# One rotation of three bank pairs for scores and maxima in a fused attention and mixture-of-experts layer

## What was changed

The scores' two tiles and the three single banks become three tiles of two banks, `pair0` to `pair2`, and one single bank `pk`. Scores and maxima take the three pairs in turn, in the order in which TensorE fills them, and each fill waits for the reader of the tile that it takes over. The steps of maxima are now two for each pair of blocks instead of four, each of two banks, read by VectorE in one instruction over 128x1024. The small steps all go through `pk`, each waiting for the reader of the step before it. The two sorts of step are counted by semaphores of their own, and the plan's times for a step of maxima are doubled.

```diff
@@ -599,7 +599,7 @@
 
 
 
-    AHEAD, NBUF, JT = 2, 3, 4
+    AHEAD, NPAIR, JT = 2, 3, 4
     KM = 3 * D
     XQ = P // 4
     NBLK = B * NB
@@ -623,7 +623,7 @@
         js = key_order(i)
         for at, j in enumerate(js):
             other = at and near(i, js[at - 1]) != near(i, j)
-            out += [("near" if near(i, j) else "far", n, j, x, None if at == 0 else x + 1 if other else 4) for x in range(4)]
+            out += [("near" if near(i, j) else "far", n, j, t, None if at == 0 else t + 1 if other else 2) for t in range(2)]
         return out
 
     def turn_steps(n):
@@ -648,13 +648,13 @@
 
 
     place_time = lambda i, j, part: 1.0 if part == 2 else 1.5 if near(i, j) else 0.45
-    step_time = {"near": 0.46, "far": 0.22, "turn": 0.44, "rows": 0.12, "norm": 0.44, "back": 0.22, "out": 0.43,
+    step_time = {"near": 0.94, "far": 0.44, "turn": 0.44, "rows": 0.12, "norm": 0.44, "back": 0.22, "out": 0.43,
                  "turn_h": 0.22, "logit": 0.9, "count": 0.3}
 
 
 
 
-    plan, number, turning = {}, 0, []
+    plan, counted, turning = {}, {"max": 0, "step": 0}, []
     for n in range(-AHEAD, NBLK + TAIL):
         maxima = max_steps(n + AHEAD) if n + AHEAD < NBLK else []
         places = [place_time(n % NB, j, part) for j in range(n % NB + 1) for part in range(3)] if 0 <= n < NBLK else [1.0]
@@ -674,19 +674,20 @@
                 place += 1
                 now += places[place]
             now += step_time[s[0]]
-            behind = None
+            sort = "max" if s[0] in ("near", "far") else "step"
+            number, behind = counted[sort], None
             if kind < 3:
                 behind = numbers[kind][-s[4]] if s[4] else None
                 numbers[kind].append(number)
             plan[n].append((number, behind, s[:4] if kind < 3 else s, place))
-            number += 1
+            counted[sort] += 1
         turning = [] if late or not maxima else turn_steps(n + AHEAD)
     last_max = {}
     for steps in plan.values():
         for m, _, s, _ in steps:
             if s[0] in ("near", "far"):
                 last_max[s[1]] = m
-    number_of = {s: m for steps in plan.values() for m, _, s, _ in steps}
+    number_of = {s: m for steps in plan.values() for m, _, s, _ in steps if s[0] not in ("near", "far")}
 
     def order(score=None, weigh=None, bank=None, step=None):
 
@@ -710,6 +711,17 @@
                     if at == place:
                         bank(number, behind, *s)
 
+
+    units, pair_of, held_by = [], {}, {}
+
+    def take(unit):
+
+        pair_of[unit] = len(units) % NPAIR
+        held_by[unit] = units[-NPAIR] if len(units) >= NPAIR else None
+        units.append(unit)
+    order(score=lambda n, j, k, t: take(("scores", t, k)),
+          bank=lambda number, behind, kind, *_: take(("maxima", number)) if kind in ("near", "far") else None)
+
     with memory as a:
         kn, vn, qs, qe, qz, qx = first.kn, first.vn, first.qs, first.qe, first.qz, first.qx
         kx = a.sb("kx", [P, AHEAD, HH, P], F16)
@@ -734,14 +746,15 @@
         top, topf = a.sb("top", [P, JT, 8]), a.sb("topf", [P, JT, 8])
         topi = a.sb("topi", [P, JT, 8], U32)
         sums, rsum = a.sb("sums", [P, JT]), a.sb("rsum", [P, JT])
-        ps = [a.ps(f"ps{t}", [P, 2, CH]) for t in range(2)]
+        pairs = [a.ps(f"pair{n}", [P, 2, CH]) for n in range(NPAIR)]
         po = a.ps("po", [P, 4, P])
-        pm = [a.ps(f"pm{n}", [P, CH]) for n in range(NBUF)]
+        pk = a.ps("pk", [P, CH])
         kv_in, qs_in, qe_in, spread = first.kv_in, first.qs_in, first.qe_in, first.spread
         made, cleared, weights, kx_in = a.sem("filled"), a.sem("cleared"), a.sem("weights"), a.sem("kx_in")
         m_out, m_in = a.sem("m_out"), a.sems("m_in", 2)
         s_full, p_done, pair_done = a.sems("s_full", 2), a.sems("p_done", 2), a.sems("pair_done", 2)
-        bank_full, bank_done, on_done = a.sem("bank_full"), a.sem("bank_done"), a.sem("on_done")
+        max_full, max_done = a.sem("max_full"), a.sem("max_done")
+        step_full, step_done, on_done = a.sem("step_full"), a.sem("step_done"), a.sem("on_done")
         x_in, x1_done, x1_out, xb_done = a.sems("x_in", 4), a.sem("x1_done"), a.sems("x1_out", 4), a.sem("xb_done")
         wo_in, wog_done, token_step, var_done, root_step, ln_done, h_step = (
             a.sem(n) for n in ("wo_in", "wog_done", "token_step", "var_done", "root_step", "ln_done", "h_step"))
@@ -752,10 +765,6 @@
 
         def pair_over(eng, k):
             eng.wait_ge(pair_done[k % 2], k // 2 + 1)
-
-        def bank_free(eng, number):
-            if number >= NBUF:
-                eng.wait_ge(bank_done, number - NBUF + 1)
 
         with nc.Block() as block:
 
@@ -940,40 +949,45 @@
                     ins.then_inc(token_step, 1)
                     dve.wait_ge(token_step, links[0])
 
+                def maxima(number, behind, kind, n, j, t):
+                    full = pairs[pair_of["maxima", number]]
+                    dve.wait_ge(max_full, number + 1)
+                    if kind == "near":
+                        held = acc[:, n % 2, :, 2 * t * XQ:(2 * t + 2) * XQ].rearrange("p h (x c) -> p x h c", c=XQ)
+                        got = full[:, :, :].rearrange("p x (h c) -> p x h c", c=XQ)
+                    else:
+                        held = acc[:, n % 2].rearrange("p (e h) c -> p h e c", e=2)[:, 4 * t:4 * t + 4]
+                        got = full[:, :, :].rearrange("p x (h e c) -> p (x h) e c", e=2, c=P)
+                    if behind is None:
+
+                        dve.tensor_scalar(held, got, LOWEST, None, ALU.max).then_inc(max_done, 1)
+                    else:
+                        dve.wait_ge(max_done, behind + 1)
+                        dve.tensor_tensor(held, got, held, ALU.max).then_inc(max_done, 1)
+
                 def bank(number, behind, kind, n, j=0, r=0):
-                    full = pm[number % NBUF]
-                    dve.wait_ge(bank_full, number + 1)
                     if kind in ("near", "far"):
-                        if kind == "near":
-                            held = acc[:, n % 2, :, r * XQ:(r + 1) * XQ]
-                            got = full[:, :].rearrange("p (h c) -> p h c", c=XQ)
-                        else:
-                            held = acc[:, n % 2].rearrange("p (e h) c -> p h e c", e=2)[:, 2 * r:2 * r + 2]
-                            got = full[:, :].rearrange("p (h e c) -> p h e c", e=2, c=P)
-                        if behind is None:
-
-                            dve.tensor_scalar(held, got, LOWEST, None, ALU.max).then_inc(bank_done, 1)
-                        else:
-                            dve.wait_ge(bank_done, behind + 1)
-                            dve.tensor_tensor(held, got, held, ALU.max).then_inc(bank_done, 1)
+                        return maxima(number, behind, kind, n, j, r)
+                    full = pk
+                    dve.wait_ge(step_full, number + 1)
...
@@ -1024,22 +1038,23 @@
                         return
                     pair_over(dve, k)
                     if n:
-                        dve.wait_ge(bank_full, number_of[("norm", n - 1)] + 1)
+                        dve.wait_ge(step_full, number_of[("norm", n - 1)] + 1)
                     dve.tensor_copy(on[:, :, :], po[:, :, :]).then_inc(on_done, 1)
                 order(bank=bank, weigh=weigh)
 
             @block.scalar
             def _(act):
                 def score(n, j, k, t):
+                    full = pairs[pair_of["scores", t, k]]
                     act.wait_ge(s_full[t], k + 1)
                     if k >= 2:
                         pair_over(act, k - 2)
                     if near(n % NB, j):
                         act.activation(pt[:, k % 2, :, t * 64:t * 64 + 64].rearrange("p h (x c) -> p x h c", x=2),
-                                       ps[t][:, :, :].rearrange("p x (h c) -> p x h c", c=XQ), ACT.Exp, scale=SCALE).then_inc(p_done[t], 1)
+                                       full[:, :, :].rearrange("p x (h c) -> p x h c", c=XQ), ACT.Exp, scale=SCALE).then_inc(p_done[t], 1)
                     else:
                         act.activation(pt[:, k % 2].rearrange("p (e h) c -> p e h c", e=2)[:, :, 4 * t:4 * t + 4],
-                                       ps[t][:, :, :].rearrange("p e (h c) -> p e h c", c=P), ACT.Exp, scale=SCALE).then_inc(p_done[t], 1)
+                                       full[:, :, :].rearrange("p e (h c) -> p e h c", c=P), ACT.Exp, scale=SCALE).then_inc(p_done[t], 1)
 
                 def step(n):
 
@@ -1051,6 +1066,16 @@
             @block.tensor
             def _(pe):
                 pe.wait_ge(made, 2)
+
+                def pair_free(unit):
+
+                    if held_by[unit]:
+                        what, *which = held_by[unit]
+                        if what == "scores":
+                            pe.wait_ge(p_done[which[0]], which[1] + 1)
+                        else:
+                            pe.wait_ge(max_done, which[0] + 1)
```

(73 more changed lines are left out.)

## The program it belongs to

```python
h = layernorm(x) * (1 + ca) + sa                      # modulated by c
q, k, v = split_heads(h @ Wq + bq), split_heads(h @ Wk + bk), split_heads(h @ Wv + bv)
scores = einsum('bhid,bhjd->bhij', q, k)
rel_idx = clip(j - i + P - 1, 0, P - 1)
bias = take_along_axis(einsum('bhid,pd->bhip', q, rel_key), rel_idx, axis=3)
logits = where(j <= i, (scores + bias) * scale, -inf)
out = einsum('bhij,bhjd->bhid', softmax(logits, axis=-1), v)
x = x + ga * (out @ Wo + bo)
h = layernorm(x) * (1 + cb) + sb
# gate, top 2 of 8 experts, three layers each, weighted sum: untouched by the change
x = x + gb * ffn(h)
```

## Where the time went without the edit

| What | Value |
|---|---|
| Time, median of 3 runs | 3650.45 us (3648.26 to 3654.25) |
| Profiled execution: its own time, its span | 3658.74 us, 3656.7 us |
| TensorE busy (PE) | 3269.9 us, 89% |
| TensorE weight loads (PEld, overlap PE) | 2785.9 us, 76% |
| VectorE busy | 2378.0 us, 65% |
| ScalarE busy | 1460.8 us, 40% |
| GpSimd busy | 1390.3 us, 38% |
| Mean granted TensorE clock | 0.947 of full speed |

### One profiled run, no edit

How to read it: one execution, slowest core, us unless ns; L and a number is a source line. 1 busy time by engine, 2 the same in 40 slices (tenths; PEclk the granted TensorE clock), 3 DMA queues, 4 the chain that set the end, 5 groups by cost and what they waited for, 6 DMA issues and landing times. The chain is left out here.

```text
span 3656.7 us, 168459 instructions
## 1 busy us (share of the span) xinstructions
PE 3269.9 (89%) x74848; PEld 2785.9 (76%) x74848; DVE 2378.0 (65%) x4756; ACT 1460.8 (40%) x1765; POOL 1390.3 (38%) x1575
## 2 busy tenths in 40 slices
PE   6867999999999999999999999989999998489980
PEld 4546888887888888887888888888888887368770
DVE  8864677776366777744667777356677761466774
ACT  3641233345523333453223344622333455345551
POOL 5664433223364332225533322355332302212556
PEclk8987999999999999999999999999999999689995
DMA  4863101101311100104111110221110000544654
GB/s 126 237 192 90 36 25 40 31 17 31 101 55 45 40 26 22 31 17 125 45 31 40 31 31 17 68 88 45 31 31 22 27 8 19 173 132 144 197 174 146
DMA packets 243369, 254.89 MB, mean 70 GB/s; under 512 B 99496, under 2 KB 186380, under 8 KB 242524
## 3 DMA queue, kind: packets, MB, share of 16 engines
q1 hardware_dynamic: 222204, 202.68, 18.7%
q0 software_dynamic: 20448, 41.45, 3.7%
HBM read 151.36 MB, written 92.59 MB: 67 GB/s over the span
## 5 line engine op out<-in xcount | busy, mean ns | idle before, releaser
L958 DVE TENSOR_TENSOR att_acc<-att_pm,att_acc 128x512 f16<-128x512 f32 x1920 | 1262.9, 687 | 478.6 <-PE att_pm L1065 241.6
L1038 ACT ACTIVATE att_pt<-att_ps 128x1024 f32<-128x1024 f32 x560 | 573.2, 1024 | 1378.7 <-PE att_ps L1068 1378.7
L1065 PE MATMUL att_ps<-att_qx,table_x 68*128 68x64 f16 x8960 | 724.1, 194 | 0.1
L1068 PE MATMUL att_ps<-att_qz,table_z 128*128 128x64 f16 x8960 | 721.3, 194 | 0.0
L1041 ACT ACTIVATE att_pt<-att_ps 128x1024 f32<-128x1024 f32 x528 | 513.6, 1023 | 368.9 <-PE att_ps L1086 368.6
L149 POOL TENSOR_TENSOR att_qx<-att_qe,mask_i 64x1024 f16<-64x1024 f16 x128 | 239.4, 1887 | 1013.1 <-PE att_po L1169 970.5
L1068 PEld LDWEIGHTS att_ps<-att_qz,table_z 128*128 128x128 f16 x8960 | 617.3, 99 | 0.0
L1065 PEld LDWEIGHTS att_ps<-att_qx,table_x 68*128 68x128 f16 x8960 | 614.7, 99 | 0.2 <-issue 0.2
L1169 PE MATMUL att_po<-att_pt,att_vn 128*32 128x128 f32 x17408 | 602.1, 280 | 0.2 <-ACT att_pt L1038 0.2
L1169 PEld LDWEIGHTS att_po<-att_pt,att_vn 128*32 128x32 f32 x17408 | 451.8, 111 | 74.6 <-issue 51.6
L1061 PE MATMUL att_ps<-att_qs,att_kn 113*128 113x64 f16 x8960 | 450.2, 194 | 36.0 <-DMA att_qs<-s_m 36.0
(11 more groups left out here) (211 smaller groups left out, 3902.8 us busy)
## 6 DMA issues: line engine op xcount, KB each, us to landing
att_qe<-s_q SPq DMA_DIRECT2D x256, 128.0 KB
moe_xs<-s_h SPq DMA_DIRECT2D x78, 256.0 KB, 2.7
s_y<-moe_y SPq DMA_DIRECT2D x78, 256.0 KB, 2.4
s_v<-att_vn SPq DMA_DIRECT2D x32, 512.0 KB, 5.4
att_vn<-s_v SPq DMA_DIRECT2D x64, 256.0 KB, 3.4
att_qs<-s_q SPq DMA_DIRECT2D x128, 66.0 KB
att_kn<-s_k SPq DMA_DIRECT2D x128, 64.0 KB, 2.5
att_x<-in_x SPq DMA_DIRECT2D x64, 128.0 KB, 6.3
```

The source lines that it names most:

```text
L958: dve.tensor_tensor(held, got, held, ALU.max).then_inc(bank_done, 1)
L1038: act.activation(pt[:, k % 2, :, t * 64:t * 64 + 64].rearrange("p h (x c) -> p x h c", x=2), ps[t][:, :, :].rearrange("p x (h c) -> p x h ...
L1065: last = pe.matmul(groups[:, :, g], keep["table_x"][:, y:y + P], qx[0:G * D + G, s, x * (XQ // G) + g], start=False, stop=(g == XQ // G - ...
L1068: last = pe.matmul(groups[:, :, g], keep["table_z"][:, y:y + P], qz[:, s, x * (XQ // G) + g], start=False, stop=(g == XQ // G - 1), skip_g ...
```

## Measured

Slower: a run takes 2.9% more time than it did.

The changed kernel takes 3758.12 us (median, 3747.49 to 3766.81) against 3653.12 us before (3647.10 to 3658.42) in the same comparison: a ratio of 1.0287, 95% interval 1.027 to 1.0305. It is about 105 us slower.

The account below looks back on a forecast made before the run. The prediction took TensorE to bound the kernel in the attention stage. From 3650 us it took 30 for stalls given back and added 13 for shared banks and 2 for small steps: 3635 us, range 3595 to 3680.

Parts of the forecast that it names:

- What bounds the stage: Attention stage: TensorE bounds it, busy 392.3 of 400 us from 500 to 900 us; only its idle time can change.
- VectorE's saving: VectorE's maxima: 1088 instructions of about 1.2 us replace 2176 narrow ones, saving some 180 us off the path.
- What the faster maxima give back: TensorE's weight-load waits: of 45 us real stall, faster maxima and the small steps' own bank give back 30 us.
- Small steps in one bank: Small steps wait for the step before, about 2 us in all, as other fills lie between.
- Sharing pairs between scores and maxima: Far scores' fills wait while ScalarE still holds their pair: 0.05 us on each of 264 far pairs, 13 us.
- The other side: TensorE stops one unit behind VectorE held up by token steps: 0.1 us for 544 pairs, no gain, 3700 us; slower 0.30.

## Review

### Why the change made the kernel slower, and where the prediction went wrong

The forecast was 3635 us, faster by 15; measured were 3758 us against 3653, slower by 105. The direction was wrong and the time lies outside the range of 3595 to 3680.

The main cause is the single bank for the small steps: TensorE cannot fill the next small step before VectorE has read the last one. That wait alone, put into the kernel before in the changed kernel's order of work, took it from 3634 to 3717 us.

**What bounds the stage: right.** TensorE was said to bound attention, so that only its idle time can move. Matmul counts are equal, the stage grew from 2793.0 to 2890.2 us and the stages around it did not, and in the profiled executions it is TensorE's idle time that rose (by 97.8 us) while its busy time fell (by 9.5).

**VectorE's saving: right in kind.** The wide instruction was put at about 1.2 us and measured 1223 ns. The 180 us of saving were put too high: the maxima's busy time fell by 107.7 us. The fixed part of an instruction, put at 0.17 us by ScalarE's 1024 elements in 1024 ns, measured 0.15 us for each instruction less (1223 ns against twice 687), and narrow instructions that followed each other closely had overlapped in part (1920 of 687 ns are 1319 us, the row before has 1262.9), which the mean of one does not show. It was rightly called off the path.

**What the faster maxima give back: too much, but of the right sign.** 30 us were forecast for faster maxima and a bank of their own for the small steps. In the changed kernel, splitting the wide read into two again costs about 22 us (3781 against 3758, each beside its own runs of the kernel before). The bank of their own gave nothing: it was the loss.

**Small steps in one bank: the step that failed.** The forecast gave it 2 us, "as other fills lie between". In 98 of 608 cases none does: in TensorE's order that small step comes directly behind another. In 35 of these places a norm (a block's output transposed for its normalisation) stands behind a turn (running maxima transposed for their reduction), and in 12 a rows (the reduced maxima transposed) behind a back (the normalised output transposed back). With three banks in rotation and the same order of work the norm's fill waited 1.1 us in all behind that reduction; with one bank TensorE must wait for VectorE's read, 0.69 us for the reduction of a turn, and for whatever stands ahead of that read in VectorE's queue, up to 1.2 us for a wide maxima. The waits of matmuls at small fills rose from 55.7 to 131.0 us. The largest, 48.0 us in 41 times, is the norm's behind a reduction whose result it does not use. Three runs show the cost. The kernel before, with each small step made to wait for the reader of the one before, took 3715 us, 63 more. Put into the changed kernel's order (maxima in units of two banks), the same wait cost 83 us, 3634 to 3717. And the changed kernel with only its small steps moved, so that mostly 1.3 us of planned work lies between two of them, took 3615 us, 143 less, while the same move on the old banks was worth some 14 (ratios of 0.9957 and 0.9919 to the kernel before). That the collisions of small steps in one bank are the main cause is therefore shown from both sides.

The profile of before held a warning that was read as a gain: its weight loads waited 39.1 us behind the turn's reduction with three banks (9.6 of them a rows that needs the reduction itself), which a bank of their own was to give back in part. And the plan's shares (norm at 0.15 of a block or a little later, the second turn at 0.139) put the two close together.

**Sharing pairs between scores and maxima: 13 us forecast, between none and 41 measured.** It was put down to ScalarE's exponentials holding a pair. The trace shows VectorE instead: the fill of far scores waited 9.5 us in 27 times behind the maxima instruction. With the changed order and each small step waiting for the reader of the one before, the old banks took 3717 us and the changed kernel 3758 us, so sharing costs 41 us more than the wide instruction gives back while small steps collide. TensorE's waits at fills of maxima and scores were 22 us there and 54 in the changed kernel. With small steps held apart and the same order on both sides, shared pairs with the wide instruction took 3615 us and the old banks 3625 us, so the two together have no net cost then. Sharing without the wide instruction was not run in that order. The likely reason, argued and not tested alone, is that a stall of TensorE in the one bank leaves VectorE late, and a late maxima now stops a score too.

**The other side.** The strongest rival was given as TensorE stopping one unit behind a VectorE held up by small steps, 3700 us. It had the right pair of engines and the wrong bank, and was itself too small.

**The clock.** The granted clock fell too, and part of the loss may be its doing. In one place TensorE idled 2.5 of 8 us, and the clock read 0.88, 0.50 and 0.77 in the next three stretches of 2 us: its lower level of 1.2 GHz. Over the span it fell from 0.947 to 0.935; (1 - 0.935) x 3745.0 less (1 - 0.947) x 3656.7 gives 50 us as the most that this can be of the 88 us between the two profiled spans, since part of that time is idle anyway. Holding the small steps apart raised it to 0.951. In the kernel before with the added wait, 63 us slower, it was 0.944: by the same working at most some 14 us of the 58 between the two profiled spans, so there most of the cost is the waiting itself. Stall and clock were not taken apart by a run, and for the 41 us that come with the shared pairs (clock 0.943 to 0.935) the clock's part stays open.

**Wide reads and rotating banks.** The Trainium skill, Advanced Engine Details and Errata, "The Read-Write Bubble", says that one instruction can read several banks and that large tiles keep the overhead between instructions small; the traces agree, with 1223 ns against twice 687. The Trainium skill, Perfetto Trace Analysis, "Matmuls", says that independent groups of matmuls should rotate through different PSUM banks so that reading one overlaps the next group. The trace agrees: where the added wait took that overlap from the small steps, with three banks still in rotation, the kernel lost 63 us.

### What to carry to other kernels

Before banks are taken from a rotation, list the order in which the filling engine works and count how often two fills that would share a bank stand side by side; such a place can cost the reader's time plus the queue ahead of it. Here the change lost 105 us with 98 such places, and with 19 the same banks ran 37 us faster than the kernel before, most of which the new order alone gave on the old banks too. Small work that is cheap in one engine's busy time need not be cheap as a handshake: the same kernel went from 3758 to 3615 us by moving small steps apart, without one instruction less. When banks are regrouped, retune the order with them, and judge the regrouping only after that.

### What was not expected of the hardware and the kernel

Placing maxima in units of two banks, with everything else as before, made the kernel before 18 us faster (3634 against 3652 us); why was not looked into. In the place looked at, short stalls of TensorE were followed by more than their own length: after 0.78, 0.37 and 1.40 us within 8 us came some three microseconds at the lower clock. Neither the reader of the maxima nor ScalarE slowed on the shared banks: narrow reads of the shared pairs took 685 ns, 687 before, and the exponentials 1025 ns, 1024 before.
